# Second cross attention's scores as three f16 passes, its keys made from x in two row passes, and a re-spaced filler schedule, in an eight-core decoder kernel

### What is the reference?

```python
def _L1_xattn_ref(x, latents, ln_m_w, ln_m_b, ln_l_w, ln_l_b, Wq, Wkv, Wout):   # HEADS = 8, DIM_HEAD = 64
    xn = layernorm(x, ln_m_w, ln_m_b)
    ln = layernorm(latents, ln_l_w, ln_l_b)
    q = ln @ Wq
    kv_input = jnp.concatenate([xn, ln], axis=-2)
    k, v = jnp.split(kv_input @ Wkv, 2, axis=-1)
    ...
    sim = jnp.einsum('bhid,bhjd->bhij', q * scale, k)
    attn = jax.nn.softmax(sim, axis=-1)
    out = jnp.einsum('bhij,bhjd->bhid', attn, v)
    ...
    return out @ Wout

x = x + _L0_ffn_ref(_layernorm(x, axis=-1), ...)
x = x + _L1_attn_ref(_layernorm(x, axis=-1), ...)
x = x + _L1_xattn_ref(ctx_1024, _layernorm(x, axis=-1), ...)
```

### What does the change do?

The second cross attention's folded queries and turned keys are split into a high and a low f16 part, each scaled by 16. The scores become three passes (high by high, high by low, low by high) that add up in the same f32 buffer. ScalarE writes the high parts out of PSUM, VectorE the low ones. The key rows from x are made on VectorE in two passes (mean off and weight on, then root on and bias on) ahead of the turn, and TensorE turns them finished; before, plain normalized rows were turned, and weight and bias were put on twice, once on the turned side and once on the row side. Beside that, the other edits: the last expert's sums and their variances go in two pairs of tiles, with a reciprocal root for each pair; the value products and the folding of heads 2 and 3 have other places in the order; and the streams have other counts and places, with short ones of 256 columns between the turns of one group.

```diff
+QK_UP = 2.0 ** 4
+S1_BACK = SCALE1 / (QK_UP * QK_UP)
...
-        qkT = late[:, 0, 0:H1 * P].rearrange("p (h q) -> p h q", h=H1)
+        qkhl = sb("qkhl", [P, 2, H1, P], F16)
+        kvhl = sb("kvhl", [P, 2, KEYS], F16)
...
-            rstds(2)
+            rstd(2, 0)
+            for n in range(2):
+                tiles = slice(T_OWN + 2 * n, T_OWN + 2 * n + 2)
+                rsqrt(rs[:, tiles], ve[:, tiles], var_ready, 6 + n, rstd_ready)
...
-            for n, tiles in ((7, slice(T_OWN, T_OWN + 1)), (8, slice(T_OWN + 1, T_OWN + TB))):
+            for n, tiles in ((8, slice(T_OWN, T_OWN + 1)), (9, slice(T_OWN + 1, T_OWN + TB))):
                 rsqrt(rs[:, tiles], ve[:, tiles], var_ready, n, rstd_ready)
...
+                act.wait_ge(rest_copied, 2)
+                act.activation(kvhl[:, 0, SEQ:KEYS], kvT[:, SEQ:KEYS], ACT.Copy, scale=QK_UP).then_inc(kv_high, 1)
...
+            begin_em()
             v_out(0)
-            begin_em()
+            v_out(1)
             heads_in(0)
             heads_in(1)
-            v_out(1)
-            heads_in(2)
-            heads_in(3)
...
+            heads_in(2)
+            heads_in(3)
...
+            def own_keys():
+                act.wait_ge(zT_ready, 3 * NT + 1)
+                act.activation(kvT[:, 0:P], B(3)[:, 0:P], ACT.Copy).then_inc(xT_ready, 1)
...
             def keys_in(src, k0, k1, turned):
                 act.wait_ge(zT_ready, 3 * NT + turned)
-                act.activation(kvT[:, k0:k1], src[:, k0:k1], ACT.Identity, scale=col("lw"), bias=col("lb")).then_inc(xT_ready, 1)
-
+                act.activation(kvhl[:, 0, k0:k1], src[:, k0:k1], ACT.Copy, scale=QK_UP).then_inc(kv_high, 1)
...
-
+                act.activation(qkhl[:, 0, 2 * n:2 * n + 2, :], B(4 + n)[:, 0:2 * P].rearrange("p (h q) -> p h q", q=P), ACT.Copy,
+                               scale=QK_UP).then_inc(qk_high, 1)
+
+            own_keys()
             keys_in(B(3), 0, P, 1)
...
-                               scale=SCALE1, accum_out=sm1[:, 0, h:h + 1]).then_inc(p_ready, 1)
+                               scale=S1_BACK, accum_out=sm1[:, 0, h:h + 1]).then_inc(p_ready, 1)
...
-            def turn(k, tiles=range(NT)):
+            def turn(k, tiles=range(NT), filler=None):
                 for t in tiles:
+                    if filler is not None and t > tiles[0]:
+                        stream(filler, 1, 2 * P)
                     pe.wait_ge(z_ready, NT * k + t + 1)
                     tr(B(Z_BANK[k][t // TB])[:, P * (t % TB):P * (t % TB) + P], Z[:, t, :], ident).then_inc(zT_ready, 1)
...
-            stream(4, 4)
-            turn(0, range(TB))
+            stream(4, 5)
+            turn(0, range(TB), 4)
             context_keys()
-            stream(4, 1)
-            turn(0, range(TB, NT))
+            stream(4, 2)
+            turn(0, range(TB, NT), 4)
             outputs(0)
             mean_squares(0)
             value_rows(0)
             outputs(1)
             mean_squares(1)
             value_rows(1)
-            stream(6, 8)
-            turn(1, range(TB))
-            stream(6, 1)
+            stream(6, 11)
+            turn(1, range(TB), 6)
+            stream(6, 2)
...
+            stream(1, 3)
...
-                if n == NE + 5:
-                    v1(0)
+            v1(0)
+            v1(1)
...
             pe.wait_ge(l_heads, 16)
             fold_heads(0)
+            stream(3, 2)
             fold_heads(1)
-            v1(1)
-            fold_heads(2)
-            fold_heads(3)
-            pe.wait_ge(v_done, 2)
-            turn(2, range(TB, NT))
-            pe.wait_ge(wh_copied, 4)
-            stream(4, 6)
+            stream(3, 3)
+            pe.wait_ge(v_done, 1)
+            turn(2, range(TB, NT), 3)
+            stream(3, 4)
...
+            pe.wait_ge(wh_copied, 2)
...
-            stream(5, 8)
+            pe.wait_ge(u_sum, 1)
+            fold_heads(2)
+            stream(5, 2)
             pe.wait_ge(h_ready, 1)
-            stream(5, 12)
+            fold_heads(3)
+            stream(5, 10)
...
-                    tr(o[:, P * t:P * t + P], Z[:, T_OWN + t, :], ident).then_inc(zT_ready, 1)
+                    tr(o[:, P * t:P * t + P], kvX[:, t, :], ident).then_inc(zT_ready, 1)
...
+            stream(5, 1)
...
             def scores1(h):
-                pe.wait_ge(qk_copied, h // 2 + 1)
+                pe.wait_ge(qk_low, h // 2 + 1)
                 if h >= 3:
 
                     pe.wait_ge(tp_copied, h - 2)
                     pe.wait_ge(tc_copied, h - 2)
                 if h == 0:
-                    pe.wait_ge(xT_ready, 4)
-                for k0, k1 in ((0, SEQ), (SEQ, KEYS)):
-                    ins = mm(pair[h % 3][:, k0:k1], qkT[:, h, :], kvT[:, k0:k1], start=True, stop=True)
+                    pe.wait_ge(kv_low, 3)
+                for p, (x, m) in enumerate(PASSES):
+                    for k0, k1 in ((0, SEQ), (SEQ, KEYS)):
+                        ins = mm(pair[h % 3][:, k0:k1], qkhl[:, x, h, :], kvhl[:, m, k0:k1], start=(p == 0), stop=(p == 2))
                 ins.then_inc(sc_ready, 1)
...
+            pe.wait_ge(qk_low, 4)
+            pe.wait_ge(kv_made, 1)
...
+            def low_context():
+                dve.wait_ge(kv_high, 1)
+                dve.scalar_tensor_tensor(kvhl[:, 1, SEQ:KEYS], kvT[:, SEQ:KEYS], QK_UP, kvhl[:, 0, SEQ:KEYS], ALU.mult, ALU.subtract).then_inc(kv_low, 1)
...
+                for k in range(2):
+                    tiles = (T_OWN + 2 * k, T_OWN + 2 * k + 1)
+                    for t in tiles:
+                        i = t - T_OWN
+                        ins = dve.scalar_tensor_tensor(X[:, t, :], B(DOWN_BANK[n % 2])[:, P * i:P * i + P], gate[:, t, n % NE:n % NE + 1],
+                                                       X[:, t, :], ALU.mult, ALU.add)
+                    if k == 1:
+                        ins.then_inc(dn_used, 1)
+                        dve.wait_ge(dn_used, 2 * NE)
+                    else:
+                        link(ins)
+                    for t in tiles:
+                        ins = dve.bn_stats(st[:, t, :], X[:, t, :])
+                    link(ins)
+                    for t in tiles:
+                        ins = dve.bn_aggr(mv[:, t, :], st[:, t, :])
+                    link(ins)
+                    dve.tensor_scalar(ve[:, tiles[0]:tiles[0] + 2], mv[:, tiles[0]:tiles[0] + 2, 1], 1.0 + EPS, EPS * EPS,
+                                      ALU.mult, ALU.add).then_inc(var_ready, 1)
             dve.tensor_scalar(ve1[:, :], mv[:, :, 1], EPS, None, ALU.add).then_inc(y_arg, 1)
-            normal(2, 1)
+            for t in range(T_OWN, T_OWN + TB):
+                dve.wait_ge(rstd_ready, 6 + (t - T_OWN) // 2)
+                dve.tensor_scalar(Z[:, t, :], X[:, t, :], mv[:, t, 0:1], rs[:, t:t + 1], ALU.subtract, ALU.mult).then_inc(z_ready, 1)
...
+            def less_mean(tiles):
+                for t in tiles:
+                    ins = dve.scalar_tensor_tensor(Z[:, t, :], X[:, t, :], mv[:, t, 0:1], bias[:, LW:LW + D], ALU.subtract, ALU.mult)
+                link(ins)
+
+            def latent_rows(tiles):
+                for t in tiles:
+                    dve.scalar_tensor_tensor(kvX[:, t - T_OWN, :], Z[:, t, :], rs[:, t:t + 1], bias[:, LB:LB + D], ALU.mult, ALU.add).then_inc(z_ready, 1)
+
+            def low_keys(n, src, k0, k1):
+                dve.wait_ge(kv_high, n + 1)
+                dve.scalar_tensor_tensor(kvhl[:, 1, k0:k1], src[:, k0:k1], QK_UP, kvhl[:, 0, k0:k1], ALU.mult, ALU.subtract).then_inc(kv_low, 1)
+
+            def low_queries(n):
+                dve.wait_ge(qk_high, n + 1)
+                dve.scalar_tensor_tensor(qkhl[:, 1, 2 * n:2 * n + 2, :], B(4 + n)[:, 0:2 * P].rearrange("p (h q) -> p h q", q=P), QK_UP,
+                                         qkhl[:, 0, 2 * n:2 * n + 2, :], ALU.mult, ALU.subtract).then_inc(qk_low, 1)
...
-            for i in range(TB):
-                t = T_OWN + i
-                dve.wait_ge(rstd_ready, 7 if i == 0 else 8)
-                dve.tensor_scalar(Z[:, t, :], X[:, t, :], mv[:, t, 0:1], rs[:, t:t + 1], ALU.subtract, ALU.mult).then_inc(z_ready, 1)
-
+                if tiles is mine:
+                    less_mean(mine)
+            dve.wait_ge(rstd_ready, 8)
+            latent_rows(mine)
+            less_mean(others)
+            dve.wait_ge(rstd_ready, 9)
+            latent_rows(others)
             dve.wait_ge(z_ready, 3 * NT + TB)
-            link(dve.tensor_tensor(kvX[:, 0:TB, :], Z[:, T_OWN:T_OWN + TB, :], along(LW, TB, D), ALU.mult))
-            dve.tensor_tensor(kvX[:, 0:TB, :], kvX[:, 0:TB, :], along(LB, TB, D), ALU.add).then_inc(kv_made, 1)
+            low_keys(1, B(3), 0, P)
+            low_queries(0)
+            low_keys(2, B(2), P, SEQ)
+            for n in range(1, 4):
+                low_queries(n)
 
...
-                dve.tensor_scalar(mx1[:, 1, h:h + 1], mx1[:, 0, h:h + 1], -SCALE1, None, ALU.mult).then_inc(max_ready, 1)
```

(61 more changed lines are left out.)

### Where does the old version spend its time?

How to read it: one execution, slowest core, us unless ns; L and a number is a source line. 1 busy time by engine, 2 the same in 40 slices (tenths; PEclk the granted TensorE clock), 3 DMA queues, 4 the chain that set the end, 5 groups by cost and what they waited for, 6 DMA issues and landing times.

```text
span 178.6 us, 3431 instructions; the slowest of 8 cores (172.3 to 178.6 us)
## 1 busy us (share of the span) xinstructions
PE 163.5 (92%) x1271; PEld 111.5 (62%) x1271; DVE 126.0 (71%) x360; ACT 96.0 (54%) x215; POOL 28.6 (16%) x71
## 2 busy tenths in 40 slices
PE   7989997799999999999899999799996969999982
PEld 2338953354564555777677778445972648789971
DVE  0386672747788959897899996758897677774561
ACT  2178032446756356189965987747733545636021
POOL 3081268741000110011000100400003000000110
PEclk9995559879999999999999999969999999999998
DMA  4529992000000000000000000000000000000000
GB/s 92 172 94 288 321 341 95 2 0 0 4 4 2 4 4 0 0 0 6 0 0 0 0 6 0 0 0 4 2 0 0 0 0 4 0 0 0 4 0 15
DMA packets 1832, 6.52 MB, mean 37 GB/s; under 512 B 331, under 2 KB 664, under 8 KB 1432
## 3 DMA queue, kind: packets, MB, share of 16 engines
q1 hardware_dynamic: 1528, 6.15, 10.9%
q10 hardware_dynamic: 288, 0.16, 0.4%
HBM read 6.24 MB, written 0.07 MB: 35 GB/s over the span
## 4 chain that ended last, share of the span: by engine, by line
PE 67%; DVE 18%; ACT 4%; issue 4%; DMA 4%; POOL 2%; DVEq 0%; ACTq 0%
PE banks L989 12%; PE banks L1004 7%; PE banks L1206 5%; PE banks L1188 5%; PE banks L770 4%; PE banks L932 4%; PE banks L902 4%; DMA X<-in_x 4%; POOL rs L365 2%; PE banks L1195 2%; DVE mx L1361 2%; PE banks L863 2%; PE banks L804 2%; PE banks L778 2%; PE banks L838 2%
## 5 line engine op out<-in xcount | busy, mean ns | idle before, releaser
L365 POOL TENSOR_TENSOR rs<-ve,half 128x4 f32<-128x4 f32 (+3 forms) x13 | 11.8, 906 | 129.2 <-DVE ve L1266 43.6
L770 PE MATMUL banks<-dense 128*128 128x512 bf16 x76 | 24.1, 470 | 1.4 <-POOL dense L355 1.3
L989 PE MATMUL banks<-xhl,uphl 128*128 128x512 f16 x96 | 23.3, 379 | 0.0
L624 ACT ACTIVATE turned<-banks,gate 128x128 f32<-128x128 f32 x60 | 17.2, 382 | 2.7 <-PE banks L1004 1.7
L1004 PEld LDWEIGHTS banks<-w_dn,hid 128*128 128x128 f32 x128 | 16.6, 192 | 2.4 <-issue 0.6
L1361 DVE TENSOR_REDUCE mx<-banks 128x8 f32<-128x616 f32 x16 | 12.7, 798 | 7.0 <-PE banks L863 6.9
L1004 PE MATMUL banks<-w_dn,hid 128*128 128x128 f32 x128 | 16.7, 275 | 0.0
L770 PEld LDWEIGHTS banks<-dense 128*128 128x128 bf16 x76 | 8.5, 119 | 13.0 <-issue 7.6
L544 ACT ACTIVATE turned<-banks 103x1024 f32<-103x1024 f32 (+1 forms) x16 | 12.2, 810 | 7.1 <-PE banks L915 7.1
L989 PEld LDWEIGHTS banks<-xhl,uphl 128*128 128x128 f16 x96 | 9.4, 100 | 8.1 <-issue 0.4
L1474 DVE SCALAR_TENSOR_TENSOR hid<-banks,queries 128x512 f32<-128x512 f32 x16 | 11.0, 685 | 1.1 <-ACT queries L613 1.1
(11 more groups left out here) (263 smaller groups left out, 320.5 us busy)
## 6 DMA issues: line engine op xcount, KB each, us to landing
bias<-in_rows SPq DMA_DIRECT2D x1, 1152.0 KB, 12.0
w_up<-in_up SPq DMA_DIRECT2D x1, 1024.0 KB, 9.2
w_heads<-in_heads SPq DMA_DIRECT2D x1, 1024.0 KB, 16.9
w_mid<-in_mid SPq DMA_DIRECT2D x1, 676.0 KB, 6.0
X<-in_x SPq DMA_DIRECT2D x2, 256.0 KB, 6.7
w_dn<-in_down SPq DMA_DIRECT2D x1, 512.0 KB, 11.1
w_ffn<-in_ffn SPq DMA_DIRECT2D x1, 512.0 KB, 13.8
early<-in_early SPq DMA_DIRECT2D x1, 487.0 KB, 7.9
```

The costliest lines, as they stand in the source:

```text
L365: pool.tensor_tensor(o, i, half[0:o.shape[0], 0:o.shape[1]], ALU.pow).then_inc(done, 1)
L624: ins = act.activation(weighted[:, n % 2, P * i:P * i + P], B(DOWN_BANK[n % 2])[:, P * i:P * i + P], ACT.Copy, scale=gate[:, t, e:e + 1])
L770: mm(B(o), dense[:, 0:P], dense[:, :], start=True, stop=True)
L989: ins = mm(o, uphl[:, w, e, FE * s:FE * s + FE], xhl[:, x, SEQ * b:SEQ * b + SEQ], start=(p == 0), stop=(p == 2))
```

### How long did it take before?

| what | number |
|---|---|
| time, median of 3 runs | 181.43 us (181.22 to 184.87) |
| the profiled execution's own time | 180.35 us |
| its span on core 2, the slowest | 178.6 us |
| spans of cores 0 to 7 | 172.9, 178.2, 178.6, 172.3, 176.4, 173.3, 174.1, 173.6 us |
| granted TensorE clock of cores 0 to 7 | 0.978, 0.940, 0.940, 0.967, 0.949, 0.980, 0.980, 0.980 |
| busy on core 2: TensorE, VectorE, ScalarE, GpSimd | 163.5, 126.0, 96.0, 28.6 us |
| chain that ended last on core 2 | TensorE 67%, VectorE 18%, ScalarE 4%, issue 4%, DMA 4% |
| streams (L770) on core 2 | 76 products, 24.1 us busy, 470 ns each |

### What did the forecast say?

TensorE was taken to set the pace, with core 2 last at half clock. From 181.4 us, 2.0 us (1.4 + 0.6 + 0.5 - 0.5) and 4.0 us for the early clock came off: 175.4 us, range 172.8 to 181.0 us.

### Faster or slower?

New time over old: 0.9526, so faster.

| what | before | after |
|---|---|---|
| time, median of 5 runs | 182.51 us (181.22 to 184.87) | 174.39 us (172.54 to 180.2) |
| ratio of the times | | 0.9526, 95% interval 0.9411 to 0.9641 |
| span of the slowest core in the profiled execution | 178.6 us (core 2) | 172.6 us (core 7) |
| spans of cores 0 to 7 | 172.9, 178.2, 178.6, 172.3, 176.4, 173.3, 174.1, 173.6 us | 170.8, 169.2, 169.4, 172.4, 169.8, 172.4, 169.1, 172.6 us |
| granted TensorE clock of cores 0 to 7 | 0.978, 0.940, 0.940, 0.967, 0.949, 0.980, 0.980, 0.980 | 0.999, 1.0, 1.0, 0.990, 1.0, 0.990, 1.0, 0.990 |

The kernel became 4.7% faster. The ratio (by it the kernel takes 0.9526 of its former time) leaves out the one run of after at 180.2 us, in which two cores of one die had a mean clock of 0.929 and 0.922.

What follows compares the result with a forecast made beforehand.

Steps and rivals of the forecast that it cites:

- the later edits: Second cross attention and last experts: scores 1.4, paired sums 0.6, streams and turns 0.5, less low parts 0.5: 2.0 us.
- the early clock: Early stage: if enough of the gap is covered, cores 1 and 2 keep 2.4 GHz; about 4 to 5 us less.
- the 0.49 us gap ahead of the first turns of normalized tiles: Early stage, core 2: TensorE's clock fell to half after this gap; one more stream and short ones should cover it.
- the three added streams behind the value rows: Early stage: if the clock still falls, these streams alone cost 1.3 us at half clock.
- Scores of six steady heads: Second cross attention: a head's scores go from 1.04 to 0.80 us with f16 passes; six heads give back 1.4 us.
- Low parts on VectorE: Second cross attention: low parts of keys and queries stand ahead of the first row maximum and cost 0.5 us.
- Paired sums and streams around them: Last experts: sums in two pairs overlap GpSimd's 1.02 us, giving 0.6 us; streams and turns around it give 0.5 us.

### Why was the prediction right, and where it was not?

Forecast were 175.4 us with a range of 172.8 to 181.0, by two causes: about 4 us from a TensorE clock that no longer stays at half on some cores in the early stage, and 2.0 us from the later edits. Measured were 174.39 us. The cause was right in kind, the place of the fall was half right, and the nearness of the number is in part luck.

**Main cause: the early clock, right in kind.** The profiled slowest core of the kernel before ran at half clock (0.50) from 15 to 25 us; every core of the changed kernel shows 1.00 there, and its slowest core reaches the last expert's sums at 106.05 instead of 111.25 us. These 5.2 of the 6.0 us of span are the outcome. With the added streams of the early stage alone, the kernel took 175.41 us; with all else changed but these put back, 180.65 us. The added streams make the long fall rare: over 180 us came 12 of 19 runs of the kernel before and 3 of 4 of the changed kernel with these streams put back, but 1 of 17 runs of the four kernels that have them all. That one, 180.2 us, is the changed kernel's own; two of its cores had a mean clock of 0.929 and 0.922, and no trace shows where they fell. All five runs of before that the 4.7% was measured against took 181.2 us or more. Where the kernel before did not fall for long it took 177.2 to 177.8 us on two chips, and against these the change gives about 3 us.

**Which gap it was: the step that failed.** The forecast put the fall down to the 0.49 us gap ahead of the first turns of normalized tiles, and held the three added streams behind the value rows for a cost of 1.3 us should the clock be low. The slowest core did fall at the first turns, and the kernel before, given the other early streams but not the ones there, still had a core at 0.50 between 15 and 20 us. But the gap is still 0.44 us long after the change while the clock holds, so that gap by itself was not the cause; whether the stream more ahead of it, the short ones between the turns or the one more between the two groups made the difference was not measured. And it was not the only fall. The added streams at the first turns alone left 179.29 us, with two of four runs over 181: cores fell behind the second turns, after gaps of 0.94, 0.55 and 0.87 us, where two query products then took 2.08 instead of 1.13 us. The streams that were priced as a cost, with those around the second turns, take this second fall away; without the ones at the first turns they give 177.09 us. Both halves are needed, since the slowest of eight cores sets the time. The gaps at the second turns are in the trace of the kernel before too, on a core that was not the slowest (0.95 us ahead of the turns on core 0, in a slice of 10 us with a clock of 0.83 behind it).

**Scores of six steady heads, 1.4 us: right in the product, missed in what became of it.** A head's scores fell from 1.04 to 0.76 us on the path, and where the clock held, the heads took 20.8 instead of 22.0 us: 1.2 us. But on the slowest core TensorE waited 2.02 us ahead of the first turn of probabilities (1.78 before), the clock fell to half, and the same stretch took 21.96 us. So the f16 scores gave nothing to the changed kernel's median: with f32 scores in their place it took 173.97 us, on another occasion. With seven more streams in that gap and the f16 scores it took 172.51 us, which is 1.46 us less on the same chip, and the one run of the changed kernel whose cores all kept 0.999 or more took 172.54 us. This fall was in no term of the sum.

**Low parts on VectorE, 0.5 us: over-sized.** From the row statistics to the first row maximum it takes 6.78 instead of 6.54 us, to the first turn of probabilities 9.53 instead of 9.37: a cost of 0.16 us on the path. The forecast's 0.5 us came from no row. VectorE had room for the low parts, since two passes of 0.69 us that it made over the rows behind the turn are gone; without the low parts, in the kernel with f32 scores, the first scores start 5.74 us behind the row statistics instead of 5.83.

**Paired sums and streams around them, 0.6 + 0.5 us: right as a sum, not in its parts.** From the last expert's first sum to the gated attention's first product the stretch shrank from 7.78 to 6.76 us, by 1.02. GpSimd's root for the first two tiles, 0.70 us, now runs beside the sums of the next two, and six streams of 2.77 us have become four of 1.03 us at full clock. The end of the turns comes 5.20 us behind the first sum instead of 5.43, so the pairs gave 0.2 us by then, and the other 0.8 us lie behind the turns, where the streams stood.

The forecast's total was near by luck in part, because misses went against each other: the early stage gave 5.2 us, not 4, and the scores gave nothing.

The Trainium skill, "TensorE: Matmul & The Clock Gate", section "What's actually happening", says that the throttled state is the default and that activity releases it. By that rule, streams whose results nobody reads are worth their place if they lie in a gap; the runs agree (172.51 against 174.39 us for seven streams, 175.41 against 177.2 us and over for the early ones). The same section of the Trainium skill calls the number of slow products at a kernel's start variable from run to run for one kernel. Here such a spread shows later in the kernel: 7 of 14 runs of the kernel before took 177.2 to 177.8 us, and the other seven 181.4 us or more with a core at a mean clock of 0.931 or less.

### What carries over to other kernels?

When TensorE sets the pace, read the granted clock of every core by short stretches before pricing a faster product, and look at all gaps on the cores that did well, not only at the one that fell in this execution: on the slowest of eight cores the next unprotected gap takes over. A product made cheaper can widen the wait behind it (here from 1.78 to 2.02 us); if the clock falls in that wait, the saving is gone, and filler products in it can cost nothing (here 1.67 us of them in a 2.02 us wait).

### What did the runs show that was not expected?

Equal waits had unequal effects. After the same 2.02 us wait ahead of the first turn of probabilities three of eight cores of the changed kernel fell (mean clock 0.990, all at 172.4 us or more) and five did not. In the changed kernel with the early streams put back, seven of eight fell. Each of these ten cores had a mean clock of 0.72 over the 6 us behind the wait. In the five kernels with f32 scores the wait there was 1.78 us, and in their profiled executions none of 40 cores fell; with seven more streams it was 0.42 us, and none of eight fell. So this fall goes with the cheaper scores and the longer wait behind them: 10 of 16 against none of 48 core executions. The wait's length alone does not tell: six of those sixteen cores held, and in the early stage cores fell where no gap was as long as 1 us. Why one core holds and its neighbour falls stays open.
